# The last layer's first norm taken batch by batch behind the last additions of the attention

## The diff under test

The norm is no longer taken per quad. `mean` takes statistics and mean of one batch, `one_root` the root of one batch, and each is placed by a table of times of its own (`MEAN_AT`, `APPLY_AT`). The mean of batch b waits for the addition of output product b alone (`before(dve, 6, b)`). The turns get a table of times too (`TURN_AT`), ACT's part of a turn is placed 0.4 and DVE's 0.9 behind PE's. The w turns 4 and 5 move from the attention's end to behind pass 2. All gate passes are placed 2.4 earlier against the tile work (`GATE`), pass 0 waits for less (`before(pe, 4)`: the attention's last probabilities), pass 1 and the first low part of `e_hs` for all eight additions. The load of w block 6 no longer waits for the attention's last stored tile.

```diff
+    def mean(self, dve, x, j):
+        dve.bn_stats(self.stats[:, j], x)
+        dve.drain()
+        return dve.bn_aggr(self.mv[:, j], self.stats[:, j])
+    def one_root(self, pool, j):
+        pool.tensor_scalar(self.var[:, j:j + 1], self.mv[:, j, 1:2], EPS, None, ALU.add)
+        pool.drain()
+        return pool.tensor_tensor(self.rstd[:, j:j + 1], self.var[:, j:j + 1], self.power[:, j:j + 1], ALU.pow)
...
+            if n == 6:
+                eng.wait_ge(dve_x, units - N_BATCH + batch + 1)
...
-    GATE, CHUNK, DOWN = 0.5, 11.4, 8.0
+    GATE, CHUNK, DOWN = -1.9, 11.4, 8.0
...
-    LOADED, NORM, MEANS = -32.0, (-23.0, 0.2), (-20.5, 2.7)
+    LOADED, ACT_BEHIND, DVE_BEHIND = -32.0, 0.4, 0.9
+    MEAN_AT = (-33.5, -33.2, -27.9, -20.9, -13.9, -7.9, -4.9, -1.7)
...
-                    if n == 2 * RING:
-                        before(sp, 5)
...
-                    if k == 0:
-                        before(pe, 5)
+                    if k < 2:
+                        before(pe, (4, 6)[k])
...
+            def means():
+                for b in range(N_BATCH):
+                    yield MEAN_AT[b]
+                    if b == 0:
                         before(dve, 1)
+                    before(dve, 6, b)
+                    norm[b // HALF].mean(dve, resid[:, b], b % HALF).then_inc(s_means, 1)
+            def normal():
+                for b in range(N_BATCH):
+                    yield APPLY_AT[b]
+                    dve.wait_ge(s_root, b + 1)
+                    if b >= HALF:
+                        dve.wait_ge(s_turn, 1 + turn_index["x", b - HALF])
+                    norm[b // HALF].apply(dve, xn(b), resid[:, b], b % HALF).then_inc(s_xn, 1)
...
                     yield main_at(c, half) + 10.0
+                    if k == 0:
+                        before(dve, 6)
                     dve.wait_ge(s_hhigh, k + 1)
```

43 lines of the change are left out of this document (15 added, 28 removed).

## What the kernel has to compute

```python
x = x + _L3_xattn_ref(_layernorm(x, axis=-1), ctx_4096, ctx_4096, L3_xattn_Wq, ...)
x = x + _L3_ffn_ref(_layernorm(x, axis=-1), L3_ffn_w1, L3_ffn_w2, L3_ffn_w3)

def _layernorm(x, axis=-1, eps=1e-05):
    m = jnp.mean(x, axis=axis, keepdims=True)
    v = jnp.var(x, axis=axis, keepdims=True)
    return (x - m) / jnp.sqrt(v + eps)

def _L3_ffn_ref(x, w1, w2, w3):          # w1, w2: 1376 x 512, w3: 512 x 1376
    dq1, dq2, dq3 = nf4_quant_dequant(w1), nf4_quant_dequant(w2), nf4_quant_dequant(w3)
    gate = jnp.einsum('bsd,hd->bsh', x, dq1)
    up = jnp.einsum('bsd,hd->bsh', x, dq2)
    h = jax.nn.silu(gate) * up
    return jnp.einsum('bsh,dh->bsd', h, dq3)
```

## Where the time went without the edit

| | us |
|---|---|
| median of 3 runs | 1920.86 |
| lowest and highest | 1917.88, 1923.21 |
| the profiled execution, its own time | 1920.06 |
| its span in the trace | 1918.2 |
| PE busy | 1748.8 (91%) |
| DVE busy | 1464.6 (76%) |
| ACT busy | 1067.1 (56%) |
| POOL busy | 1071.9 (56%) |

### One profiled run, no edit

The page is one execution under the profiler, slowest core; times in us unless marked ns, Lnnn a source line. Parts: engine busy times, 40 slices in busy tenths (PEclk is TensorE's granted clock), DMA queues, the critical chain, the costliest instruction groups (busy, mean ns, idle before and its releaser), DMA issues.

```text
span 1918.2 us, 26217 instructions
## 1 busy us (share of the span) xinstructions
PE 1748.8 (91%) x8645; PEld 1434.1 (75%) x8645; DVE 1464.6 (76%) x2540; ACT 1067.1 (56%) x2555; POOL 1071.9 (56%) x948
## 2 busy tenths in 40 slices
PE   5867899999999999878798899999999999889999
PEld 4656678888888878766566788888888888768777
DVE  6985798999899995587746778888888888858730
ACT  5335677877777775541553465555555655536520
POOL 7666575565655655553403486676776866616600
PEclk9899999999999999998889899999999999989999
DMA  3011111111211111210110111111111110012111
GB/s 132 1 61 41 59 57 50 50 51 58 64 45 50 50 56 34 72 48 1 39 49 13 39 45 45 39 39 39 51 38 39 34 47 26 24 50 67 55 40 39
DMA packets 54134, 88.06 MB, mean 46 GB/s; under 512 B 9008, under 2 KB 15792, under 8 KB 53744
## 3 DMA queue, kind: packets, MB, share of 16 engines
q1 hardware_dynamic: 54000, 86.39, 14.7%
HBM read 75.62 MB, written 10.75 MB: 45 GB/s over the span
## 4 chain that ended last, share of the span: by engine, by line
DVE 25%; PE 24%; issue 14%; POOLq 11%; POOL 10%; ACT 8%; DVEq 6%; DMA 1%; SPq 0%; ACTq 0%
DVE b_st_u L211 7%; POOLq L284 7%; PE e_ps L66 6%; PE c_ps L66 5%; POOLq L282 4%; DVEq L212 4%; POOL d_roped L1097 3%; PE b_ps_o L66 3%; PE b_ps_job L66 2%; ACT b_st_sign L192 2%; PE d_ps_job L66 1%; POOL d_pt_sign L281 1%; PE d_ps_o L66 1%; DVEq L136 1%; POOL d_wo L1102 1%
## 5 line engine op out<-in xcount | busy, mean ns | idle before, releaser
L66 PE MATMUL b_ps_o<-b_wo,b_oT 128*128 128x512 f32 x768 | 191.0, 398 | 20.4 <-DVE b_oT L1344 20.4
L66 PE MATMUL d_ps_o<-d_wo,d_oT 128*128 128x512 f32 x768 | 195.2, 404 | 12.2 <-DVE d_oT L1343 12.2
L66 PE MATMUL d_ps_job<-xnT,d_wq 128*128 128x512 f32 x768 | 194.8, 407 | 1.7 <-DVE d_rot_b L1353 1.6
L281 POOL TENSOR_SCALAR b_pt_sign<-b_pt_sign 128x512 f32<-128x512 f32 x112 | 80.9, 722 | 204.3 <-ACT b_pt_sign L273 194.1
L66 PE MATMUL b_ps_job<-xnT,b_wq 128*128 128x512 f32 x768 | 189.0, 398 | 6.3 <-DVE b_qT L1344 6.2
L66 PEld LDWEIGHTS b_ps_o<-b_wo,b_oT 128*128 128x128 f32 x768 | 145.5, 191 | 56.7 <-DVE b_oT L1344 26.6
L66 PEld LDWEIGHTS d_ps_o<-d_wo,d_oT 128*128 128x128 f32 x768 | 146.2, 192 | 52.3 <-DVE d_oT L1343 19.0
L211 DVE SCALAR_TENSOR_TENSOR b_st_u<-b_st_sign,b_st_u 128x512 f32<-128x512 bf16 x182 | 176.5, 970 | 9.5 <-issue 0.9
L1097 POOL TENSOR_TENSOR d_roped<-d_rot_a,d_rot_b 128x512 f32<-128x512 f32 x80 | 103.5, 1294 | 139.9 <-DVE d_rot_b L1353 139.9
L66 PEld LDWEIGHTS b_ps_job<-xnT,b_wq 128*128 128x128 f32 x768 | 141.8, 189 | 37.2 <-issue 8.6
L66 PEld LDWEIGHTS d_ps_job<-xnT,d_wq 128*128 128x128 f32 x768 | 144.5, 193 | 33.1 <-issue 2.3
(11 more groups left out here) (359 smaller groups left out, 4287.8 us busy)
## 6 DMA issues: line engine op xcount, KB each, us to landing
b_raw<-in_wq_dram SPq DMA_DIRECT2D x32, 256.0 KB, 2.6
b_raw<-in_wo_dram SPq DMA_DIRECT2D x32, 256.0 KB, 2.7
d_raw<-in_wq_dram SPq DMA_DIRECT2D x32, 256.0 KB, 2.7
d_raw<-in_wo_dram SPq DMA_DIRECT2D x32, 256.0 KB, 2.8
e_nat<-dequantized SPq DMA_DIRECT2D x30, 256.0 KB, 3.0
b_st_v<-in_quantized_dram SPq DMA_DIRECT2D x13, 256.0 KB, 3.0
dequantized<-b_st_u SPq DMA_DIRECT2D x13, 256.0 KB, 2.9
a_ctx_in<-in_ctx_dram SPq DMA_DIRECT2D x8, 256.0 KB, 5.0
```

What stands on the lines that cost most here:

```text
L66: i = pe.matmul(out, a, b, start=first and t == 0, stop=last and t == len(terms) - 1)
L281: pool.tensor_scalar(sign, sign, 0.5 * NF4_RISES[k], 0.0 if k else 0.5 * sum(NF4_RISES[:14]) - 1.0, ALU.mult, ALU.add)
```

## Forecast, written ahead of the run

No engine was taken to bound the whole seam; behind it PE's passes and DVE's list run side by side. The terms sum to -13.1 us from 1920.06, 1907.0, plus 0.8 for the median: 1907.8 us, range 1902.5 to 1914.5.

## On the chip

The edit saved 0.57% of the run time.

| | before | changed |
|---|---|---|
| median of 5 runs, us | 1920.86 | 1911.37 |
| lowest and highest | 1917.88, 1923.21 | 1910.24, 1916.36 |
| ratio, 95% interval | | 0.9943 (0.9927 to 0.9959) |
| the profiled execution, its own time | 1920.06 | 1911.37 |
| its span | 1918.2 | 1909.4 |

The change makes the kernel 0.57% faster, 9.5 us by the medians. (The table ahead of the prediction has the first three of the five runs of the kernel before.) The forecast was 1907.8 us with a range of 1902.5 to 1914.5.

What follows compares the result with a forecast made beforehand.

Steps and rivals of the forecast that it cites:

- term 1: Attention's end to pass 0: PE's idle 5.18 us goes and pass 0 starts at 1693.0 instead of 1697.43, -4.4 us.
- term 2: Pass 0 to pass 4: four passes and six turns take 24.7 us instead of 32.8, -8.1 us.
- term 3: From pass 12: its wait, the smaller ones behind it and its low clock go, with hidden products earlier, -4.9 us.
- term 4: First rest turn, ahead of pass 18: waits for POOL's tile stored and read back, +0.8 to +2.9 us, taken as +1.9.
- 5, low clock of pass 18: Behind about 3 us of PE idle at the first rest turn, one pass at low clock is charged, +1.6 us.
- (a) to (f): Attention's end replayed with the trace's durations: starts of output products 3 to 7 and x turn 4, up to pass 0.
- (d): x turn 4, ahead of output product 6, needs apply 4: a new PE wait of 3.0 us, product 6 at 1682.75.
- A: Clock low for longer, at output product 7 and pass 0 as well: 3.8 us less gain, 1911.6 us; chance 0.15.
- B: Contention on DVE beside POOL's sums: seven applies each 0.9 us longer, 6.3 us less gain, 1914.1 us; chance 0.08.
- D: Passes start earlier but ACT and DVE interleave worse: terms 3 to 5 become a 12 us loss, about 1919; chance 0.05.
- C: More gain: full clock at output product 6 (1.7 us) and before pass 18 (1.6 us), 1904.5 us; chance 0.09.
- E: Slower than before: roots wait on POOL behind sums, seven batches pay 2.2 us uncovered, 1923.1 us; chance 0.03.

Runs made afterwards that it cites:

- before_short: Kernel before with the additions of the last six signs left out of POOL's second decoded tile: 1922.07 us, ratio 1.0002 to the kernel before.
- after_short: Changed kernel with the additions of the last six signs left out of POOL's second decoded tile: 1907.94 us, ratio 0.9935 to the kernel before.
- load_early: Changed kernel with the load of the second tile's codes issued 8 steps earlier on SP: 1910.95 us, ratio 0.9954 to the kernel before.
- before_gate: Kernel before with only the gate shift made (-1.9 for 0.5): 1926.04 us, ratio 1.0011 to the kernel before.
- gate_back: Changed kernel with only the gate shift taken back (0.5 for -1.9): 1907.15 us, ratio 0.9903 to the kernel before.

## Looking back

### Why the prediction was right, and where it was wrong

All gains in us against the kernel before, from product 2.

| term | forecast | measured |
|---|---|---|
| 1, handover, to pass 0 | -4.4 | -4.27 |
| 2, first four passes, to pass 4 | -8.1 | -8.28 |
| 3, waits at passes 12 to 14 | -4.9 | -3.01 |
| 4, first rest turn set by POOL, to pass 18 | +1.9 | +2.58 |
| 5, low clock of pass 18 | +1.6 | +1.92 |
| 6, one rest turn more behind the last pass | +0.8 | +0.48 |
| sum at the down products | -13.1 | -10.58 |

The measured column rests on one execution of each kernel. The rest to the end is 0.26 us, the down products having taken 63.21 us for 62.95. The spans give the same: 8.8 us apart, and 10.3 with the 1.52 us of the late start.

**Terms 1 and 2, and luck.** They came within 0.2 us, but part of that is chance. In the trace of the kernel before output product 7 took 4.62 us, and the forecast counted on getting 1.6 of it back. In before_short, with the same order there, it took 3.06 and pass 0 stood at 43.94. Against that trace term 1 is -2.17, term 2 is -8.66, and the two together -10.8 instead of -12.55. The changed order scatters as well: pass 0 stands at 41.77, 43.05 and 41.06 in changed, after_short and load_early. The mechanism is in the rows either way: the idle 5.18 us and the two waits for `e_xn` between the passes are gone.

**The seam, (a) to (f).** Output product 3 came 1.85 us later (1.6 forecast), product 4 2.93 earlier (3.5), product 5 4.80 (4.8), product 7 2.10 (2.4). The wait of (d) was 3.74 us for 3.0: apply 4 took 1.40 us, beside POOL's closing product of the attention's tile. An apply past 1 us was one of the signs of being wrong, and this one was (the first two took 1.94 together). The low clock that I charged to product 6 was 1.0 and not 1.7, and the one I had not expected fell on product 3, whose 1.36 us were nearly gone by product 5. Replaying the order with the durations of the trace gave six starts in a row within 0.6 us but for product 6, which came 2.2 us earlier and not 3.2 for the slow apply.

**The root.** I took 1.04 us for the power and 1.4 in all. The one-column power took 0.57, so it goes neither by columns nor by the operation alone (a quarter of 1.04 would be 0.26). It changed little: roots 0 to 5 were ahead of their applies, applies 6 and 7 waited 0.21 and 0.49 us for theirs, and PE for neither.

**Pass 4 to pass 18 is the step that failed.** Terms 3 and 4 together were to give 3.0 us and gave 0.43: from pass 4 to pass 18 PE took 90.94 us before and 90.51 after. The gate shift moves two weight loads on SP ahead of the load of the second tile's codes. The prediction did not follow SP's list, and that load held both streams.

In term 3 it held DVE. Hidden product 9 came 16.0 us earlier, nearly as forecast (16.8), and pass 12 did not wait; but passes 13 and 14 waited 0.68 and 1.85 us for hidden products 10 and 11, where the forecast had no wait. With the codes loaded early PE takes 60.37 us from pass 4 to pass 14 and not 61.95, so 1.6 of the 1.9 us that term 3 lacks are this load. What is left is the wait of 1.19 us ahead of pass 14. The trace of the kernel before could have shown it: hidden products 9, 10 and 11 stand 7.5 us apart in the kernel before, each behind four sums, and a pass with its turn takes 5.9. Nor is the gain the shift's alone, as the term has it. The two sums fewer are worth 4.96 us in the kernel before (before_gate), but in the changed kernel gate_back takes 61.37 us without the shift, 3.6 less than before: hidden product 3 came 16.3 us earlier there, and 12.65 with the shift (14.0 forecast). With the codes in time the shift adds 1.0.

In term 4 the load held POOL's second tile. I took the stream to start 13.0 us earlier and to lose up to 2.2 of its idle time. It began 11.87 earlier; the first tile took 1.75 less, the gap behind it was 0.7 longer and the second tile took 0.9 more, so it ended 12.05 earlier. And the working counted 1.4 us for the rest turn that no longer stands ahead of pass 18, the whole way from 1819.68 to 1821.13; but two rest turns stand in that stretch and one is left, and it was worth 0.68. So pass 18 came 12.98 us earlier and not 15.5; in load_early it came 15.5 earlier, 0.7 of it by apply 4. (The release of the rest turn adds up to 1819.1, not 1819.2, which changes nothing.) Had term 3 been right, it would have made the idle stretch longer and the end no earlier, for POOL set the rest turn, which after_short shows.

**The sign of the gate shift.** The forecast books the shift as a gain of 4.9 us with costs of 4.3 behind it. It is a net loss of 7.5 us in the changed kernel, of which 0.7 are there at pass 0, and no gain in the kernel before (1.0 us lost by the trace, not told from nothing by the ratio). The rest of the change alone is worth 18.1 us at the down products (200.69 to 182.61), and the shift took 7.5 of them back. The forecast came near because terms 1 and 2 had the right mechanism and terms 4 to 6 the right sign, not because each part was understood.

**The rivals.** A (1911.6) has the measured time, but not by its mechanism: pass 0 ran at full clock, 5.71 us. B asked for seven slow applies; three or four took longer than 0.55 us (1.94 for the first two together, 0.69, 1.40), and one of them is seen to count, 0.9 us. D was half true: terms 3 to 5 gave -3.0 + 2.6 + 1.9, a loss of 1.5 where a gain of 1.4 was forecast, not one of 12 (which by its own terms would have been 1921 and not 1919). C and E did not come.

### What to carry to other kernels

When PE gets earlier, list the streams beside it that feed its later steps and follow each through its middle: every wait of its load queue and every turn on the engines that it borrows, not only its start. A load that stands behind waiting ones can hold two engines at once: the one that decodes and the one that makes its scale. An edit that removes a wait of 5 us, and is seen to remove it, can still gain nothing if what is late next is 0.5 us behind; so try each part of a change alone. Count times from the last row that both kernels share, and a difference of 1 us can be read where medians differ by 3 without cause, as long as a second trace shows that the clock did not make it.
